# A cross-attention and feed-forward kernel on one core: smaller first loads, other PSUM banks for two kinds of job, and transposes of the identity in the first wait

## The chip, the cores and the metric

The kernel runs on one core of a Trainium2 chip. The metric is the device time of one execution in microseconds; three executions of the kernel before took 653.92, 655.74 and 655.85 us. TensorE (PE) multiplies and transposes, writing into eight PSUM banks of 128 x 512 fp32. ScalarE (ACT), VectorE (DVE) and GpSimd (POOL) convert and move data; SyncE (SP) issues the DMAs. Each engine works through its own queue of instructions in order and waits on semaphores for the others.

## The reference

Four sublayers, each added to the residual `x` (2 batches x 256 tokens x 512), after a layer norm `n(.)`:

```
x = x + fake_quant(n(x)) @ fake_quant(ctx)           # ctx: 2 x 512 x 512, 8-bit steps
x = x + ffn(n(x))        # inter = x c1^T c2^T; per block of 32 rows the argmax picks a row of w1, w2
x = x + attention(n(x), kv = ctx)                    # 32 query heads, 8 key/value heads of 128
x = x + routed_lora(n(x))                            # 8 experts, the best one, rank 16
```

The keys and values are `ctx @ Wkv + bkv` (1024 context rows, 512 deep, 8 heads of 128 for each). All products that need fp32 precision are made of three products of a high and a low part.

## The kernel before, in words

**High and low parts.** An operand is kept as `hi` (a rounded copy, made by ScalarE) and `lo` (the rest, `raw - hi`, made by VectorE, for some weights by POOL). `mm3` issues hi x hi, hi x lo and lo x hi (lines 317 to 319) into one bank. A product over 512 deep is four `mm3`, that is 12 matmuls of 128x512.

**The setup stage** covers roughly the first 100 us. The context comes as 8 tiles of 128 rows (`ctx_raw`). TensorE transposes each in four 128x128 pieces into a PSUM bank (`setup_job("ctx", i)`, line 514), ScalarE copies it out (`context_high`, L956) and VectorE subtracts (`context_low`, L1307), which makes `ctxT`. The same pattern serves the biases, `c1`, four pieces of `c2` (L527, `c2_high`, `c2_together`), the quantised `x` (`xq`) and column sums of the quantised context (`col`). The tuple `SETUP` lists these jobs in order, and job n writes bank 2 + n % 2. A job waits until the job two before it has been read: `freed_by(n - 2)` is a semaphore with a count.

**Values and keys.** `KV` lists the projections: eight of the first half of the values (`("v", 0, i)`, one for each context tile), eight of keys of groups 0 to 3, eight of the second half of the values, eight of keys of groups 4 to 7. The first 24 alternate between banks 0 and 1, and each waits for the evacuation of the one two before it (`kv_read`, and `kv_low` for the first ten, whose low part VectorE takes from the bank). `evacuate` is ScalarE's copy; `v_low` and `k_low` are VectorE's subtractions.

**Order of TensorE.** Written out by hand (from line 663): context tiles 0 and 1, a transpose of the four quantisation scalars, value 0; then for each i: tile i + 1, value i (the bias transpose ahead of value 7); `c1`, key product (0, 0), c2 pieces 0 and 1, key (0, 1), c2 pieces 2 and 3, key (1, 0), and then `xq`, `col` and quantised products between keys. A value i needs `context_low(i)` and, in value 0, the low part of the value weights, quarter by quarter (`wv_lo`).

**Order of the others.** SP issues, in this order: tiles 0 and 1 (512 KB), the four quarters of the value weights (256 KB each), tiles 2 and 3 (512 KB), `x` (2 x 512 KB), tiles 4 to 7 (1024 KB), key weights (1024 KB), then small ones. ScalarE converts tiles 0 and 1, then the weights, then evacuates value i after converting tile i + 1. VectorE spreads the scalars, takes the low parts of tiles 0 and 1, copies the scalars, takes the low parts of the weights, then alternates between low parts, the first layer norm of `x`, its scaling, clipping and rounding (`x_scale`, `x_clip`, `x_round`), and clipping and rounding of the context (`context_quantised(i)` does tiles i and i + 1). POOL scales the context tiles (L430), which waits for `scales_ready`, and takes low parts of key weights (L423) and of the second half of the value weights (L419).

After the setup come the feed-forward stage in 7 chunks and the attention over 8 groups, both loops whose instructions the change does not touch.

Of the kernel before, what the change touches and what calls it, by code (L numbers as in the profile page):

```python
# [12 lines left out]
P = 128  # L13
# [29 lines left out]

SETUP = (("ctx", 0), ("ctx", 1), ("ctx", 2), ("ctx", 3), ("ctx", 4), ("ctx", 5), ("ctx", 6), ("ctx", 7), ("bias",), ("c1",),
         ("c2", 0), ("c2", 1), ("c2", 2), ("c2", 3), ("xq", 0), ("xq", 1), ("col", 0), ("xq", 2), ("xq", 3), ("col", 1))

# [6 lines left out]
KV_BANKS = (0, 1) * 12 + (5, 6, 7, 4) + (0, 1, 2, 3)  # L53
# [3 lines left out]
CTX_LOADS = ((0, 2), (2, 4), (4, 8))  # L57
# [5 lines left out]
def xattn_ffn_kernel(nc: bass.Bass, x_in, ctx_in, s1_in, z1_in, s2_in, z2_in, c1_in, c2_in, w1_in, w2_in,  # L63
                     wq_in, bq_in, wkv_in, bkv_in, wo_in, bo_in, route_in, a_in, bw_in, out):
    with ExitStack() as ctx:
# [212 lines left out]
        def setup_bank(n):  # L278
            return bank[2 + n % 2][:, :]

        def freed_by(n):

            by_vector = SETUP[n][0] in BY_VECTOR
            count = sum((job[0] in BY_VECTOR) == by_vector for job in SETUP[:n + 1])
            return (setup_low if by_vector else setup_read), count

# [38 lines left out]
        def _(sp):  # L325
# [7 lines left out]
            ctx_tiles(1)  # L333
            for b in range(BATCH):
                sp.dma_start(x[:, 2 * b:2 * b + 2, :], x_rows[:, 2 * b:2 * b + 2, :]).then_inc(ld_x[b], 16)
            ctx_tiles(2)
# [166 lines left out]
        def _(pe):  # L503
            def setup_job(*job):
                n = SETUP.index(job)
                if n >= 2:

                    pe.wait_ge(*freed_by(n - 2))
# [15 lines left out]
                elif kind == "c2":  # L524
                    pe.wait_ge(c2_spread, 4)
# [13 lines left out]
            def quantised_product(t):  # L539
                pe.wait_ge(*freed_by(SETUP.index(("xq", t))))  # L540
                pe.wait_ge(ctx_quant, MT * (t // 2 + 1))
# [5 lines left out]
            def project(*job):  # L547

                n = KV.index(job)
                if 2 <= n < 24:  # L550
                    pe.wait_ge(kv_read, n - 1)
                    if n - 2 < KV_SPLIT:
                        pe.wait_ge(kv_low, n - 1)
                if job[0] == "v":
                    half, i = job[1:]
                    pe.wait_ge(setup_low, i + 1)
                    for kk in range(KD):
                        if half == 0:
# [105 lines left out]
            pe.wait_ge(pool_const, 2)  # L664
            setup_job("ctx", 0)
            setup_job("ctx", 1)
            pe.wait_ge(scal_spread, 1)
            nc.tensor.transpose(bank[4][:, 0:4], scal_rows[:, :], ident[0:4, 0:4]).then_inc(scal_turned, 1)
            for i in range(NM):
                if 1 <= i < NM - 1:  # L670
                    setup_job("ctx", i + 1)
# [271 lines left out]
        def _(act):  # L943
# [89 lines left out]
            context_high(0)  # L1033
            context_high(1)
            value_weights_high(0)
            evacuate("v", 0, 0)
            for i in range(1, NM - 2):
                context_high(i + 1)
# [5 lines left out]
            context_high(NM - 1)  # L1044
# [215 lines left out]
        def _(dve):  # L1260
# [128 lines left out]

            dve.wait_ge(ld_scal, 64)  # L1390
            nc.vector.tensor_copy(scal_rows[:, :], scal_in[:, 0:1].to_broadcast([4, P])).then_inc(scal_spread, 1)
            context_low(0)
# [3 lines left out]
            for kk in range(KD):  # L1396
                value_weights_low(kk)
# [302 lines left out]
```

## Time and profile before

| | |
|---|---|
| median of three executions | 655.74 us |
| their range | 653.92 to 655.85 us |
| profiled execution | 653.54 us |
| its span, first to last instruction | 651.6 us |
| its mean granted TensorE clock | 0.997 |
| instructions | 9813 |

In the timelines `x4` means four instructions merged into a line, the time is from the start of the first to the end of the last, and the bracket holds the idle time ahead of them on that engine and what ended it. Matmuls are pipelined, so one begins before the last has ended, and the distance from start to start is what a matmul costs. A row that says `L317` is a line inside `mm3`; its operands tell the job.

### The profile page before, as it was taken

The numbers are of one execution on the slowest core, as the hardware profiler recorded it, in microseconds if no ns is written. First come the engines' busy times: TensorE is split into PE (matmuls) and PEld (weight loads), VectorE is DVE, ScalarE is ACT, GpSimd is POOL, SyncE is SP. The second block draws the span as 40 slices with busy tenths as digits, with TensorE's granted clock in tenths as the row PEclk, the third lists the DMA queues.
The fourth block names the chain that finished last, engine by engine and source line by source line (L and its number), as shares of the span: only waits on it lengthen the run. The fifth ranks groups of instructions, "written<-read, shape, count | busy, mean of one in ns | idle before, by whom it ended". The sixth has DMA issues, their size and how long they took to land.

```text
span 651.6 us, 9813 instructions
## 1 busy us (share of the span) xinstructions
PE 627.9 (96%) x3116; PEld 509.3 (78%) x3116; DVE 424.3 (65%) x928; ACT 339.4 (52%) x700; POOL 294.6 (45%) x260
## 2 busy tenths in 40 slices
PE   6989999999999899999999999999999999999997
PEld 5766888788888667887887887888788788788774
DVE  5883707686768386477378468458548648737855
ACT  3465323333333387377368448538528737735831
POOL 2430102212125097278268358448629727824800
PEclk9999999999999989999999999999999999999999
DMA  8303001322200300110110102012011011001201
GB/s 306 114 1 130 1 1 65 130 74 87 93 4 1 127 4 1 65 64 0 64 36 30 58 7 64 0 64 64 0 64 64 0 64 64 0 0 44 55 0 66
DMA packets 22220, 33.84 MB, mean 52 GB/s; under 512 B 5824, under 2 KB 6000, under 8 KB 22200
## 3 DMA queue, kind: packets, MB, share of 16 engines
q1 hardware_dynamic: 22192, 33.59, 15.4%
q8 instruction: 11, 0.18, 0.1%
q14 instruction: 9, 0.07, 0.0%
q10 hardware_dynamic: 8, 0.00, 0.0%
HBM read 32.53 MB, written 1.05 MB: 52 GB/s over the span
## 4 chain that ended last, share of the span: by engine, by line
PE 65%; issue 15%; DVE 8%; ACT 6%; POOL 5%; DMA 1%; POOLq 0%; DVEq 0%; ACTq 0%
PE bank L317 18%; PE bank L319 18%; PE bank L318 18%; PE bank L775 6%; POOL prob L462 3%; POOL wq_lo L453 2%; ACT prob L1157 2%; ACT probT_hi L1166 1%; ACT wo_hi L1136 1%; PE bank L588 1%; DVE o_lo L1563 1%; DVE probT_lo L1552 1%; DVE neg_max L1540 1%; DVE stats L1277 1%; POOL x L496 1%
## 5 line engine op out<-in xcount | busy, mean ns | idle before, releaser
L462 POOL TENSOR_TENSOR prob<-prob,exp_inv 128x512 f32<-128x512 f32 x128 | 133.3, 1042 | 93.9 <-DVE exp_inv L1547 93.3
L1157 ACT ACTIVATE prob<-bank,neg_bias 128x512 f32<-128x512 f32 x128 | 88.8, 694 | 70.6 <-DVE neg_bias L1542 69.9
L1552 DVE TENSOR_TENSOR probT_lo<-bank,probT_hi 128x512 fp32r<-128x512 f32 x128 | 87.8, 686 | 18.9 <-ACT probT_hi L1166 16.7
L1540 DVE TENSOR_REDUCE neg_max<-bank 128x1 f32<-128x512 f32 x128 | 87.6, 685 | 2.3
L1166 ACT CAST probT_hi<-bank 128x512 fp32r<-128x512 f32 x128 | 75.1, 587 | 17.6 <-PE bank L775 15.3
L775 PEld LDWEIGHTS bank<-ident,prob 128*128 128x128 f32 x512 | 63.1, 140 | 25.0 <-POOL prob L462 9.0
L775 PE MATMUL bank<-ident,prob 128*128 128x128 f32 x512 | 77.7, 274 | 4.9 <-POOL prob L462 4.0
L317 PE MATMUL bank<-probT_hi,v_hi 128*128 128x512 f32 x128 | 57.7, 451 | 3.2 <-DVE probT_lo L1552 3.2
L1534 DVE SCALAR_TENSOR_TENSOR q_lo<-bank,bias_q,q_hi 128x512 fp32r<-128x512 f32 x32 | 24.0, 751 | 54.0 <-ACT q_hi L1142 54.0
L1142 ACT ACTIVATE q_hi<-bank,bias_q 128x512 fp32r<-128x512 f32 x32 | 22.1, 689 | 60.6 <-PE bank L319 48.9
L442 POOL TENSOR_TENSOR w_lo<-w_raw,w_hi 128x1024 fp32r<-128x1024 f32 x7 | 16.7, 2390 | 81.4 <-ACT w_hi L1102 81.4
L317 PE MATMUL bank<-wo_hi,o_hi 128*128 128x512 f32 x128 | 52.5, 410 | 0.7 <-issue 0.7
L317 PE MATMUL bank<-k_hi,q_hi 128*128 128x512 f32 x128 | 51.3, 400 | 0.0
L317 PE MATMUL bank<-xT_hi,wq_hi 128*128 128x512 f32 x128 | 50.8, 397 | 0.3 <-DVE xT_lo L1450 0.3
L319 PE MATMUL bank<-k_hi,q_lo 128*128 128x512 f32 x128 | 50.5, 394 | 0.0
L319 PE MATMUL bank<-probT_hi,v_lo 128*128 128x512 f32 x128 | 50.4, 393 | 0.0
L318 PE MATMUL bank<-k_lo,q_hi 128*128 128x512 f32 x128 | 50.3, 393 | 0.0
L318 PE MATMUL bank<-probT_lo,v_hi 128*128 128x512 f32 x128 | 50.3, 393 | 0.0
L319 PE MATMUL bank<-xT_hi,wq_lo 128*128 128x512 f32 x128 | 50.1, 391 | 0.0
L319 PE MATMUL bank<-wo_hi,o_lo 128*128 128x512 f32 x128 | 50.0, 391 | 0.0
L318 PE MATMUL bank<-wo_lo,o_hi 128*128 128x512 f32 x128 | 49.9, 390 | 0.0
L318 PE MATMUL bank<-xT_lo,wq_hi 128*128 128x512 f32 x128 | 49.9, 389 | 0.0
(199 smaller groups left out, 1413.1 us busy)
## 6 DMA issues: line engine op xcount, KB each, us to landing
wq_raw<-in_L_xattn_Wq_dram SPq DMA_DIRECT2D x32, 256.0 KB, 3.2
wo_raw<-in_L_xattn_Wo_dram SPq DMA_DIRECT2D x32, 256.0 KB, 3.3
w_raw<-in_L_ffn_w_dram SPq DMA_DIRECT2D x7, 512.0 KB, 3.3
w_raw<-in_L_ffn_w2t_dram SPq DMA_DIRECT2D x7, 512.0 KB, 3.2
wk_raw<-in_L_xattn_Wkv_dram SPq DMA_DIRECT2D x2, 1024.0 KB, 8.9
ctx_raw<-in_ctx_dram SPq DMA_DIRECT2D x2, 512.0 KB, 5.2
wv_raw<-in_L_xattn_Wkv_dram SPq DMA_DIRECT2D x4, 256.0 KB, 5.4
x<-in_x_dram SPq DMA_DIRECT2D x2, 512.0 KB, 8.2
```

The costliest lines, as they stand in the source:

```text
L317: nc.tensor.matmul(dst, left(0), right(0), start=start, stop=False)
L318: nc.tensor.matmul(dst, left(0), right(1), start=False, stop=False)
L319: return nc.tensor.matmul(dst, left(1), right(0), start=False, stop=stop)
L442: nc.gpsimd.tensor_tensor(w2[1][:, :, :], w2_raw[:, :, :], w2[0][:, :, :], ALU.subtract).then_inc(w2_lo, 1)
L462: nc.gpsimd.tensor_tensor(prob[:, u % 4, :], prob[:, u % 4, :], exp_inv[:, u:u + 1].to_broadcast([P, CTX]), ALU.mult).then_inc(prob_made, 1)
L775: ins = nc.tensor.transpose(bank[2 + u % 2][:, m * P:(m + 1) * P], prob[:, u % 4, m * P:(m + 1) * P], ident[:, :])
L1142: nc.scalar.activation(q[0][:, head, :], q_bank(s, head), ACT.Identity, bias=bias_q[:, head:head + 1]).then_inc(q_hi, 1)
L1157: nc.scalar.activation(prob[:, u % 4, :], s_bank(u), ACT.Exp, bias=neg_bias[:, u:u + 1], scale=SCALE, accum_out=exp_sum[:, u:u + 1]).then_ ...
L1166: nc.scalar.copy(probT[quad % 2][0][:, :, j * P:(j + 1) * P], bank[2 + u % 2][:, :].rearrange("p (m n) -> p m n", m=MT)).then_inc(pT_hi, 1)
L1534: nc.vector.scalar_tensor_tensor(q[1][:, head, :], q_bank(s, head), bias_q[:, head:head + 1], q[0][:, head, :], ALU.add, ALU.subtract).the ...
L1540: nc.vector.tensor_reduce(neg_max[:, u:u + 1], s_bank(u), AX_X, ALU.max, negate=True).then_inc(nb_made, 1)
L1552: nc.vector.tensor_tensor(probT[quad % 2][1][:, :, j * P:(j + 1) * P], bank[2 + u % 2][:, :].rearrange("p (m n) -> p m n", m=MT), probT[qu ...
```

## The change

The first load is cut in two (tile 0 alone; tile 1 after the second quarter of the value weights). Values go through banks 0, 1, 6 and 7, the c2 pieces through banks 4 to 7, and the waits follow the new tables: a job waits for the last job that used its bank (`last_of`). As c2 pieces 2 and 3 now use banks of the values, piece 0 waits for all eight values to be read. TensorE turns the identity 8 times ahead of tile 0 and 14 times after it, into bank 5; tile 1 is turned inside value 0, behind its first quarter, and each later tile one value earlier than before. ScalarE converts the value weights ahead of tile 1, and tile i + 2 ahead of value i's evacuation. VectorE takes the weights' low parts ahead of the scalars and tile 1, and two of the four context quantisations move behind parts of the keys and of c2.

```diff
+SETUP_BANKS = (2, 3, 2, 3, 2, 3, 2, 3, 2, 3, 4, 5, 6, 7, 2, 3, 2, 3, 2, 3)
-KV_BANKS = (0, 1) * 12 + (5, 6, 7, 4) + (0, 1, 2, 3)
+KV_BANKS = (0, 1, 6, 7) * 2 + (0, 1) * 8 + (5, 6, 7, 4) + (0, 1, 2, 3)
-CTX_LOADS = ((0, 2), (2, 4), (4, 8))
+CTX_LOADS = ((0, 1), (1, 2), (2, 4), (4, 8))
...
+        def last_of(banks, n):
+            return max((m for m in range(n) if banks[m] == banks[n]), default=None)
...
 (SP)
             for kk in range(KD):
                 sp.dma_start(wv_raw[:, kk, :], ...)
+                if kk == 1:
+                    ctx_tiles(1)
-            ctx_tiles(1)
+            ctx_tiles(2)
             for b in range(BATCH):
                 sp.dma_start(x[:, 2 * b:2 * b + 2, :], ...)
-            ctx_tiles(2)
+            ctx_tiles(3)
...
 (PE, setup_job)
-                if n >= 2:
-                    pe.wait_ge(*freed_by(n - 2))
+                if last_of(SETUP_BANKS, n) is not None:
+                    pe.wait_ge(*freed_by(last_of(SETUP_BANKS, n)))
...
                 elif kind == "c2":
+                    if job[1] == 0:
+                        pe.wait_ge(kv_read, NM)
+                        pe.wait_ge(kv_low, NM)
...
 (PE, quantised_product)
+                pe.wait_ge(*freed_by(SETUP.index(("c2", t))))
...
 (PE, project)
-                if 2 <= n < 24:
-                    pe.wait_ge(kv_read, n - 1)
-                    if n - 2 < KV_SPLIT:
-                        pe.wait_ge(kv_low, n - 1)
+                if n < 24 and last_of(KV_BANKS, n) is not None:
+                    m = last_of(KV_BANKS, n)
+                    pe.wait_ge(kv_read, m + 1)
+                    if m < KV_SPLIT:
+                        pe.wait_ge(kv_low, m + 1)
...
                     for kk in range(KD):
+                        if kk == 1 and between is not None:
+                            between()
...
+            def turn_identity(times):
+                for _ in range(times):
+                    nc.tensor.transpose(bank[5][:, 0:P], ident[:, :], ident[:, :])
+
+            turn_identity(8)
             setup_job("ctx", 0)
-            setup_job("ctx", 1)
+            turn_identity(14)
+            project("v", 0, 0, between=lambda: setup_job("ctx", 1))
             pe.wait_ge(scal_spread, 1)
             nc.tensor.transpose(bank[4][:, 0:4], scal_rows[:, :], ident[0:4, 0:4]).then_inc(scal_turned, 1)
-            for i in range(NM):
-                if 1 <= i < NM - 1:
-                    setup_job("ctx", i + 1)
+            setup_job("ctx", 2)
+            for i in range(1, NM):
+                if i + 2 < NM:
+                    setup_job("ctx", i + 2)
...
 (ACT)
             context_high(0)
+            value_weights_high(0)
             context_high(1)
-            value_weights_high(0)
+            context_high(2)
             evacuate("v", 0, 0)
             for i in range(1, NM - 2):
-                context_high(i + 1)
+                context_high(i + 2)
                 evacuate("v", 0, i)
...
-            context_high(NM - 1)
...
 (DVE)
+            context_low(0)
+            for kk in range(KD):
+                value_weights_low(kk)
             dve.wait_ge(ld_scal, 64)
             nc.vector.tensor_copy(scal_rows[:, :], ...).then_inc(scal_spread, 1)
-            context_low(0)
             context_low(1)
             dve.wait_ge(scal_turned, 1)
             link(nc.vector.tensor_copy(scal[:, :], bank[4][:, 0:4]))
-            for kk in range(KD):
-                value_weights_low(kk)
...
             c1_low()
-            context_quantised(4)
             k_low(0)
             c2_together(0)
             c2_together(1)
-            context_quantised(6)
             k_low(1)
+            context_quantised(4)
             c2_together(2)
             c2_together(3)
+            context_quantised(6)
```

## Rows read from the trace of the kernel before

**Rows 1.** The page: busy time, share of the span and instructions.

```profile
PE 627.9 (96%) x3116; PEld 509.3 (78%) x3116; DVE 424.3 (65%) x928; ACT 339.4 (52%) x700; POOL 294.6 (45%) x260
```

**Rows 2.** The page: the chain that ended last, by engine.

```profile
PE 65%; issue 15%; DVE 8%; ACT 6%; POOL 5%; DMA 1%; POOLq 0%; DVEq 0%; ACTq 0%
```

**Rows 3.** Waits of TensorE: engine, line, releaser, us in total, times, longest.

```profile
PE bank L775 <- POOL prob L462: 4.0, 2, 3.8
...
PE bank L527 <- DVE c_stack L1328: 2.1, 2, 1.7
PE bank L317 <- DVE wv_lo L1303: 2.1, 1, 2.1
```

**Rows 4.** Stretches: us, busy PE, PEld, DVE, ACT, POOL (counts), PEclk, DMA share, GB/s.

```profile
2.00:14.00 12.00, 7.71 (x30) 6.31 (x31) 6.63 (x18) 6.07 (x11) 2.74 (x5) 1.00 1.00 337
50.00:109.00 59.00, 59.00 (x290) 46.44 (x289) 26.73 (x45) 22.36 (x44) 7.68 (x5) 1.00 0.16 54
228.00:232.00 4.00, 2.38 (x9) 1.56 (x10) 3.24 (x10) 3.61 (x10) 3.73 (x4) 0.73 0.03 12
```

**Rows 5.** Timeline of TensorE, 0 to 60 us: start, us, what.

```profile
4.20 1.94 PE L514 MATMUL bank<-ident,ctx_raw 128*128 128x128 f32 x8 [4.20 <-DMA ctx_raw<-in_ctx_dram]
...
8.99 0.63 PE L318 MATMUL bank<-wv_lo,ctxT_hi 128*128 128x512 f32 x1
...
12.40 0.39 PE L319 MATMUL bank<-wv_hi,ctxT_lo 128*128 128x512 f32 x1
12.63 0.60 PE L514 MATMUL bank<-ident,ctx_raw 128*128 128x128 f32 x4
12.98 0.47 PE L317 MATMUL bank<-wv_hi,ctxT_hi 128*128 128x512 f32 x1
...
19.05 0.60 PE L514 MATMUL bank<-ident,ctx_raw 128*128 128x128 f32 x4
...
25.46 0.60 PE L514 MATMUL bank<-ident,ctx_raw 128*128 128x128 f32 x4
26.26 0.47 PE L317 MATMUL bank<-wv_hi,ctxT_hi 128*128 128x512 f32 x1 [0.20 <-DVE v_lo L1312]
...
39.06 0.60 PE L527 MATMUL bank<-ident,c_rep 128*128 128x128 f32 x4
40.04 0.66 PE L527 MATMUL bank<-ident,c_rep 128*128 128x128 f32 x4 [0.38 <-DVE c1T_lo L1322]
...
43.06 0.39 PE L319 MATMUL bank<-ctxT_hi,wk_lo 128*128 128x512 f32 x1
45.19 0.66 PE L527 MATMUL bank<-ident,c_rep 128*128 128x128 f32 x4 [1.74 <-DVE c_stack L1328]
46.20 0.44 PE L527 MATMUL bank<-ident,c_rep 128*128 128x128 f32 x2 [0.36 <-DVE c_stack L1328]
```

**Rows 6.** The loads: a DMA issue with its landing, and its issue on SP.

```profile
ctx_raw<-in_ctx_dram SPq DMA_DIRECT2D x1, 1024.0 KB, 10.3
...
5.13 0.89 SPq L328 DMA_DIRECT2D ctx_raw<-in_ctx_dram  x1
```

**Rows 7.** Timeline of ScalarE, 0 to 60 us.

```profile
8.98 0.62 ACT L967 CAST wv_hi<-wv_raw 128x512 fp32r<-128x512 f32 x1 [0.50 <-DMA wv_raw<-in_L_xattn_Wkv_dram]
```

**Rows 8.** Timeline of VectorE, 0 to 60 us.

```profile
9.63 0.69 DVE L1303 TENSOR_TENSOR wv_lo<-wv_raw,wv_hi 128x512 fp32r<-128x512 f32 x1
...
22.46 2.90 DVE L1297 TENSOR_SCALAR xn<-x,moments,rstd 128x512 f32<-128x512 f32 x4
...
29.68 2.22 DVE L1339 TENSOR_SCALAR xn<-xn 128x512 f32<-128x512 f32 x4
...
39.90 2.91 DVE L1349 TENSOR_SCALAR ctx_raw<-ctx_raw 128x512 f32<-128x512 f32 x2
42.73 0.75 DVE L1353 TENSOR_SCALAR ctx_q<-ctx_raw 128x512 bf16<-128x512 f32 x2
```

**Rows 9.** Timeline of POOL, 0 to 60 us.

```profile
37.29 5.23 POOL L419 TENSOR_TENSOR wv_lo<-wv_raw,wv_hi 128x512 fp32r<-128x512 f32 x4 [5.67 <-ACT wv_hi L967]
```

More of the change, by code:

```diff
@@ L278, in setup_bank @@
         def setup_bank(n):
-            return bank[2 + n % 2][:, :]
+            return bank[SETUP_BANKS[n]][:, :]
         def freed_by(n):
@@ L545, in quantised_product, with project @@
                 ins.then_inc(ab_made, 1)
-            def project(*job):
+            def project(*job, between=None):
                 n = KV.index(job)
-                if 2 <= n < 24:
-                    pe.wait_ge(kv_read, n - 1)
-                    if n - 2 < KV_SPLIT:
-                        pe.wait_ge(kv_low, n - 1)
+                if n < 24 and last_of(KV_BANKS, n) is not None:
[3 more added lines that the diff above has]
+                        pe.wait_ge(kv_low, m + 1)
                 if job[0] == "v":
```

## The prediction

> **What bounds the kernel now.** I read the busy shares first: TensorE is busy for 627.9 of the 651.6 us span and the others for at most 424.3 [rows 1], so an edit pays only where it starts TensorE earlier. The chain that ended last agrees: 65% of it is TensorE and 15% issue [rows 2]. Then who TensorE waited for [rows 3]: 2.1 us for the low part of the value weights, 2.1 for the c2 stack, and 4.0 for a row of probabilities, almost all of it one wait at 229 us. The first two lie ahead of 47 us, where all of this change lies. From 50 to 109 us TensorE is busy throughout [rows 4], so what is won ahead of that is kept if no other engine is late there.
>
> The timeline of TensorE shows three more losses: 4.2 us for the first context load, and two kinds that no wait names. A 128x512 product lasts 0.63 us at 8.99 and is followed by the next 0.42 later; at 12.40 it lasts 0.39 and is followed 0.23 later (12.63) [rows 5]. The ratio is that of the 1.2 and 2.4 GHz levels, though the granted clock of this stretch is given as 1.00 [rows 4]. The pace changed at 11.3, after 2.9 us of unbroken products; ahead of them the engine had stood still for 2.1 us [rows 3]. And between transposes and the next product of values 5 and 6 lies a gap: the transposes at 25.46 take 0.35 us of the engine before the product behind them can start (12.63 to 12.98 where nothing waits), yet that product starts at 26.26 [rows 5], 0.45 late. The same happens once more, at 29.86.
>
> **Times.** I work from the profiled execution: 653.54 us, 1.94 around the span of 651.6. The median of three is 655.74, which is 2.20 more.
>
> **Term 1, the first loads and the 22 turned identities: 0.75 us.** Before, context tiles 0 and 1 come as one 512 KB load, and TensorE starts at 4.20 when it has landed [rows 5]. After, tile 0 comes alone. Eight identities start at about 1.9, when the second constant is ready, and 8 transposes took 1.94 us [rows 5], so they end near 3.7. Half the load should be there; tile 0 is turned from 3.7 instead of from 4.2. That gain of 0.5 is hidden: the products wait for the value weights. Their last quarter reaches ScalarE at 8.98 [rows 7] and is ready from VectorE at 10.24 (9.63 + 0.61 to the next instruction) [rows 8]. Nothing makes it earlier: of the bytes ahead of it one half megabyte is only reordered, and SP issues it 0.5 later. So the fourth part of value 0 starts at 10.3 instead of 11.95, and the first three parts fit before it. This is what the change does: before, with the weights landed, TensorE was behind because it ran at 0.42 per product. The 14 further identities keep it at work from 1.9 to 6.1 (at 0.11 each if the speed has doubled by then) or 7.4 (at 0.21), against the 2.9 us of work that it took before; I take the double speed from then on. Should it stay slow until 8.7, parts one and two end 0.3 later and the rest still meets the weights: 0.3 at most.
>
> Value 0 then ends at 11.0 instead of 12.63, 1.65 earlier. The scalars' transpose (0.1), tile 2, tile 3 (0.35 each) and value 1 (12 x 0.23) end at 14.6. Now comes a wait that was hidden: the new order turns tile 4 before value 2, the old one tile 3. Tile 4 is in the 1 MB load issued at 5.13, landing 10.3 later, at 15.43 [rows 6]. The bytes ahead of it are the same, so I keep 15.45. TensorE stands still for 0.9, with value 2 and everything else queued behind the transpose. With 0.35 for tile 4 and 2.76 for the products value 2 ends at 18.6. Before, it ended at 19.05, and tile 4 was still to turn (19.05, plus 0.35) [rows 5]. Like with like: 19.40 - 18.6 = 0.75. Bounds: 1.65 if the tail of the loads is there by 14.5, and -0.25 if it lands 1 us later than before.
>
> From 2 to 14 us the DMA engines are full whatever the size of each load, and move 337 GB/s [rows 4]. The Trainium skill (DMA: Bandwidth & Descriptors, Measured) speaks against the split: batch to 1 MiB or more for at least 75% of peak. By the rule term 1 would shrink or turn into a loss; by the row, where 256 KB loads stand in one queue with larger ones, it would not, and I stay with the row.
>
> **Term 2, values in four banks: 0.9 us.** Values used banks 0 and 1; value 5 waited until value 3 had been read by ScalarE and VectorE. With banks 0, 1, 6, 7 it waits for value 1. That removes 0.45 twice [rows 5]. What is late next is the context's low part, which each value needs from VectorE. There VectorE normalises x from 22.46 in 2.90 us [rows 8] and only then comes to tile 5's low part. That chain starts when value 2 is evacuated: 3.4 us after value 2's end (19.05 to 22.46). At the least it moves 0.45 with value 2 (to 22.0). But before, tile 4's low part stood inside it, waiting for ScalarE; now tile 4 is converted ahead of value 2's evacuation, and the root follows directly: I get xn from 20.6. Tile 5's low part then ends at 24.1, tile 6's at 27.7, tile 7's at 30.6. TensorE wants them at 25.5, 28.3 and 31.3. The least slack is 0.6. At the late end of the chain tile 6 is 0.9 late and the term is 0. So 0 to 0.9; I take 0.9, as two conversions leave the chain.
>
> **Term 3, c2 in four banks: 3.0 us.** Before, pieces of c2 went through banks 2 and 3. Piece 0 starts at 39.06 and takes 0.44; piece 1 starts at 40.04, 0.54 late. Piece 2 could start at 43.29 (43.06 + 0.23) and starts at 45.19, 1.90 late. Piece 3 starts at 46.20, 0.57 late (piece 2 takes 0.44) [rows 5]. Together 3.01. With banks 4 to 7 none waits for another piece. The added waits (all eight values read and their low parts made) are behind v_low 7, whose end was 37.1 before and which I have at 35.3, against 37.3 when piece 0 is wanted. Queued behind them are piece 0 and the key products. Next late would be the low parts of keys 0, needed by key 1's banks. VectorE made both behind four contended context clips: two took 2.91 us from 39.90 [rows 8]. The new order puts them behind the key parts, so key low 0 is ready at 38.8 (wanted 41.7) and key low 1 at 42.6 (wanted 44.7). The ends of this term are 2.0, if the second is 1 us later than TensorE wants it with its 2 us of margin gone, and 3.0. I take 3.0.
>
> Then nothing in the trace is late: x in bf16 is ready by 32, the context's last quarter at about 48 against column sums at 59, the quantised product now also waits for c2's piece of its bank, made 10 us earlier. The key weights (ScalarE, then POOL) hang on key products and move along.
>
> **Sum.** 0.75 + 0.9 + 3.0 = 4.65. Span 647.0, and 653.54 - 4.65 = 648.9 for an execution like the profiled one. With the median's 2.2 on top it would be 651.1. The rows do not show what differed in the two executions near 655.8; the speed of the first products is one candidate, which this change takes off the path. I put half of it on top: 650.0.
>
> **Rivals.**
> 1. VectorE takes the place of the banks: term 2 is 0 and term 3 is 2.0, total 2.75: 651.9 by the same half. For it: VectorE releases nearly every wait ahead of 47 us [rows 3, 5]. Against: the slacks above. Chance 0.2.
> 2. The second slow stretch goes away. At 229 us TensorE stood still for 3.75 us, and from 228 to 232 the granted clock is 0.73 [rows 4], between the two levels; products took twice their time until 233, 3.4 us of it, so 1.7 lost. A start 4.65 us earlier may or may not meet that. If not: 648.3. The stop itself (ScalarE waits for query weights issued behind the last query product) stays. Chance 0.15.
> 3. Loads: tail 1 us late and the weights' last quarter as late: term 1 is -0.25, total 3.65: 651.0. Chance 0.1.
> 4. Slower: VectorE's clips and scales meet POOL. Two clips took 2.91 us while POOL subtracted weights from 37.29 [rows 9]; the next two instructions on the same tiles took 0.75 [rows 8], so each clip lost 1.08. POOL now scales tiles 5 to 7 from 27.6 instead of 28.2, over VectorE's x_clip, and its scalings start 1.1 us later, as the scalars wait for the weights. If all eight of x's scales and clips lost 1.08, VectorE would be 8.6 later, 8.0 after its slack: slower by 8.0 - 4.65 = 3.3, 658.0 counting from the median's half. It decides once 5.3 us are lost. Against it: x's four clips took 2.22 us together with the same neighbour [rows 8], 0.7 more than two by two at 0.75. Chance 0.05.
>
> The Trainium skill (SBUF — State Buffer, SBUF: two separate sides) makes this an exclusive lock: the loser waits for the whole instruction. By that each clip could lose at most one POOL instruction, 1.3 us.
>
> **How the numbers follow.** The forecast has 0.5, the rivals 0.2, 0.15, 0.1 and 0.05. 0.3% is 2.0 us, about what a measurement here tells from no change. The ends of the terms sum to 1.75 and 5.55, 7.25 with rival 2; with the median's offset of 0 to 2.2 that makes 646.3 to 654.0, of which I cut a little at each end: 646.8 to 653.4. Faster by over 0.3% (below 653.8): all but rival 4 and a tenth of the rest, 0.86; within: 0.10; slower: 0.04.
>
> **What would show it.** Right: the fourth part of value 0 at 10.3; TensorE idle some 0.9 ahead of tile 4 at 15.5; no wait before values 5 and 6; c2's pieces back to back; key 1 starting at 41.7 instead of 46.40; all later stages 4.65 earlier. Wrong: value weights landing after 9, products at 0.42 apart beyond 9 us, VectorE's low parts as a releaser at 25 to 31 us, or a wait in the 46 to 100 us stretch that was full before.

## The result and the profile after

The changed kernel takes 650.15 us (median of 7, 649.59 to 651.86), the kernel before 653.92 on the same chip (median of 7, 653.60 to 656.30). The ratio is 0.993, 95% interval 0.9912 to 0.9949: faster, by 3.8 us. On a second chip the same two kernels gave 649.76 and 656.38, ratio 0.9909 (0.9893 to 0.9926); the likely reason for the difference between 0.993 and 0.9909 stands with the experiments on c2. The profiled execution took 649.59 us with a span of 647.7, against 653.54 and 651.6.

The page: busy time, share of the span and instructions of each engine.

```profile
PE 629.7 (97%) x3138; PEld 512.0 (79%) x3138; DVE 423.6 (65%) x928; ACT 339.2 (52%) x700; POOL 293.7 (45%) x260
```

TensorE has 22 more instructions than in [rows 1], the turned identities, and 1.8 us more of busy time in a span that is 3.9 shorter. So waits went, not work.

TensorE's waits in it.

```profile
PE bank L802 <- POOL prob L470: 4.2, 2, 3.8
...
PE bank L323 <- DVE wv_lo L1330: 1.2, 1, 1.2
PE bank L522 <- DMA ctx_raw<-in_ctx_dram: 0.2, 1, 0.2
```

Against [rows 3], the c2 stack is no longer a releaser, and the low part of the value weights costs 1.2 instead of 2.1. The 4.2 us ahead of the first context load [rows 5] have become 1.9 ahead of the first identity. The stop for a row of probabilities is what it was.

The timeline of TensorE, 0 to 50 us, and the stop.

```profile
1.89 1.97 PE L686 MATMUL bank<-ident 128*128 128x128 f32 x8 [1.89 <-POOL ident_b L418]
...
4.50 2.73 PE L686 MATMUL bank<-ident 128*128 128x128 f32 x14
6.99 0.48 PE L323 MATMUL bank<-wv_hi,ctxT_hi 128*128 128x512 f32 x1
7.31 0.39 PE L324 MATMUL bank<-wv_lo,ctxT_hi 128*128 128x512 f32 x1
...
10.29 0.50 PE L323 MATMUL bank<-wv_hi,ctxT_hi 128*128 128x512 f32 x1 [1.21 <-DVE wv_lo L1330]
...
16.07 0.63 PE L522 MATMUL bank<-ident,ctx_raw 128*128 128x128 f32 x4 [0.20 <-DMA ctx_raw<-in_ctx_dram]
...
19.29 0.60 PE L522 MATMUL bank<-ident,ctx_raw 128*128 128x128 f32 x4
...
25.70 0.60 PE L522 MATMUL bank<-ident,ctx_raw 128*128 128x128 f32 x4
26.05 0.48 PE L323 MATMUL bank<-wv_hi,ctxT_hi 128*128 128x512 f32 x1
...
34.77 0.60 PE L531 MATMUL bank<-ident,c_rep 128*128 128x128 f32 x4
...
37.98 1.03 PE L539 MATMUL bank<-ident,c_rep 128*128 128x128 f32 x8
...
41.63 0.82 PE L539 MATMUL bank<-ident,c_rep 128*128 128x128 f32 x6
42.20 0.47 PE L323 MATMUL bank<-ctxT_hi,wk_hi 128*128 128x512 f32 x1
...
225.46 1.11 PE L802 MATMUL bank<-ident,prob 128*128 128x128 f32 x4 [3.77 <-POOL prob L470]
```

To be seen: the first product already has the full pace behind it (6.99, the second 0.32 later, the others 0.23 apart). Then comes a new stop of 1.2 us in the middle of value 0. Behind the transposes at 25.70 the next product follows after 0.35, where before it took 0.80 [rows 5]. The pieces of c2 come in two groups without a gap. Key (1, 0) starts at 42.20; before it stood at 46.40, behind the last piece (46.20 in [rows 5] plus 0.20). That is 4.20 us.

What the terms became, each as a difference of like landmarks in the two timelines:

| | before | after | gained so far | this term | predicted |
|---|---|---|---|---|---|
| value 2 done, tile 4 turned | 19.40 | 19.29 | 0.11 | 0.11 | 0.75 |
| c1's transposes start | 35.84 | 34.77 | 1.07 | 0.96 | 0.9 |
| key (1, 0) starts | 46.40 | 42.20 | 4.20 | 3.13 | 3.0 |
| last product ahead of the stop | 225.22 | 221.30 | 3.92 | -0.28 | 0 |
| span | 651.6 | 647.7 | 3.9 | 0 | 0 |

The stop for a row of probabilities comes 3.91 us earlier and is as long as before, and from it to the end nothing is lost or won. The 0.28 goes in small steps: the shift is 4.21 at 114.16, 4.08 at 149.29 and 3.95 at 178.46, 0.02 to 0.05 at a time in a stretch without a wait. No row says why; it stays open.

The other engines, around the two places that decide. ScalarE, 4 to 12 us:

```profile
8.89 1.26 ACT L994 CAST wv_hi<-wv_raw 128x512 fp32r<-128x512 f32 x2 [1.62 <-DMA wv_raw<-in_L_xattn_Wkv_dram]
```

VectorE, 9 to 46 us:

```profile
9.54 1.33 DVE L1330 TENSOR_TENSOR wv_lo<-wv_raw,wv_hi 128x512 fp32r<-128x512 f32 x2 [1.54 <-ACT wv_hi L994]
...
18.61 0.68 DVE L1334 TENSOR_TENSOR ctxT_lo<-bank,ctxT_hi 128x512 fp32r<-128x512 f32 x1
...
21.38 1.92 DVE L1324 TENSOR_SCALAR xn<-x,moments,rstd 128x512 f32<-128x512 f32 x4
23.21 0.68 DVE L1334 TENSOR_TENSOR ctxT_lo<-bank,ctxT_hi 128x512 fp32r<-128x512 f32 x1
23.81 0.28 DVE L1339 TENSOR_TENSOR v_lo<-bank,v_hi 128x128 fp32r<-128x128 f32 x1
...
38.90 0.75 DVE L1344 SCALAR_TENSOR_TENSOR k_lo<-bank,bias_all,k_hi 128x512 fp32r<-128x512 f32 x1
...
42.55 0.75 DVE L1344 SCALAR_TENSOR_TENSOR k_lo<-bank,bias_all,k_hi 128x512 fp32r<-128x512 f32 x1 [0.48 <-ACT k_hi L1019]
43.21 1.80 DVE L1376 TENSOR_SCALAR ctx_raw<-ctx_raw 128x512 f32<-128x512 f32 x2
```

The third quarter of the value weights, not the fourth, is now what comes late: ScalarE waits for it until 8.89, and then has both. And xn starts 1.08 earlier and takes 1.92 instead of 2.90 [rows 8].

Two stretches, with the columns of [rows 4]:

```profile
2.00:14.00 12.00, 10.79 (x56) 9.32 (x57) 7.42 (x19) 6.31 (x12) 1.29 (x4) 1.00 0.98 336
...
220.00:240.00 20.00, 15.77 (x80) 12.30 (x79) 14.98 (x41) 15.40 (x36) 14.37 (x14) 0.91 0.17 54
```

The loads move as much as before (336 against 337 GB/s), and behind the stop the granted clock is still low for a while: 0.09 x 20 = 1.8 us lost.

### The profile page after: what moved, and what is told of

It reads as the page before. It is cut to its first block, busy times and chain, and to the rows that moved or that the text cites. A ratio compares the mean times of both kernels' runs of the same rounds, so it can differ in the third digit from the quotient of the medians.

```text
span 647.7 us, 9851 instructions
## 1 busy us (share of the span) xinstructions
PE 629.7 (97%) x3138; PEld 512.0 (79%) x3138; DVE 423.6 (65%) x928; ACT 339.2 (52%) x700; POOL 293.7 (45%) x260
## 3 DMA queue, kind: packets, MB, share of 16 engines
HBM read 32.53 MB, written 1.05 MB: 52 GB/s over the span
## 4 chain that ended last, share of the span: by engine, by line
PE 66%; issue 15%; POOL 6%; ACT 5%; DVE 4%; DMA 2%; SPq 1%; POOLq 0%; DVEq 0%; ACTq 0%
PE bank L323 19%; PE bank L325 18%; PE bank L324 18%; PE bank L802 6%; POOL prob L470 3%; POOL wq_lo L461 2%; ACT prob L1184 2%; DMA ctx_raw<-in_ctx_dram 2%; ACT probT_hi L1193 1%; ACT wo_hi L1163 1%; PE bank L606 1%; DVE o_lo L1590 1%; DVE probT_lo L1579 1%; DVE neg_max L1567 1%; POOL x L504 1%
## 6 DMA issues: line engine op xcount, KB each, us to landing
ctx_raw<-in_ctx_dram SPq DMA_DIRECT2D x1, 1024.0 KB, 10.2
```

## The experiments

Each starts from the changed kernel unless its heading says "in the kernel before". "Key (1, 0)" is the landmark above: 42.20 in the changed kernel. No identities, values in two banks, c2 in two banks and the old VectorE order ran beside the kernel before at 656.57 us; the identities alone, weights first, the repeat of the changed kernel and the late query weights beside 656.38; tile 4 early, the repeat of the kernel before, c2's part alone and both edits beside 656.02.

**No identities.**

```diff
-            turn_identity(8)
             setup_job("ctx", 0)
-            turn_identity(14)
             project("v", 0, 0, between=lambda: setup_job("ctx", 1))
```

> The changed kernel without its 22 turned identities. In the changed kernel the third quarter of the value weights is ready only at 10.29 us, so the first two quarters of value 0 have 3.3 us for what takes 1.8 at full speed. Theory A (the identities pay nothing here, the loads set the pace): quarters one and two run at 0.42 us per product from 6.7 us, the pace doubles about 2.9 us later as before, value 0 ends at 11.8 to 12.3, and key (1, 0) starts within 0.3 us of 42.20; time 0 to 0.3 us longer. Theory B (the doubled pace is what shortens value 0): TensorE stands still until 3.5 and again to 6.7, the pace is slow for quarters three and four too, value 0 ends at 13 to 13.5, key (1, 0) starts 1.0 to 1.5 us later.

Measured: 650.26 us (649.29 to 652.19), ratio 0.9916 (0.9897 to 0.9935), key (1, 0) at 41.92. The timeline of TensorE:

```profile
6.80 0.76 PE L323 MATMUL bank<-wv_hi,ctxT_hi 128*128 128x512 f32 x1 [2.09 <-DVE wv_lo L1328]
7.37 0.63 PE L324 MATMUL bank<-wv_lo,ctxT_hi 128*128 128x512 f32 x1
...
15.78 0.63 PE L522 MATMUL bank<-ident,ctx_raw 128*128 128x128 f32 x4 [0.17 <-DMA ctx_raw<-in_ctx_dram]
```

The first products run at the slow pace, as in the kernel before, and it costs nothing: they spend it where the changed kernel stands still for the third quarter. Tile 4 waits for its load at 15.78 all the same. In the changed kernel the 22 identities are worth nothing that these runs can show.

**The identities alone, in the kernel before.**

```diff
+            for _ in range(8):
+                nc.tensor.transpose(bank[5][:, 0:P], ident[:, :], ident[:, :])
             setup_job("ctx", 0)
             setup_job("ctx", 1)
...
+            for _ in range(10):
+                nc.tensor.transpose(bank[5][:, 0:P], ident[:, :], ident[:, :])
             for i in range(NM):
```

> The kernel before with turned identities alone: 8 ahead of context tile 0, 10 behind the transpose of the scalars. Loads, banks and orders as before. Theory A (in the kernel before the slow pace of value 0's first seven products is on the path, whereas the changed kernel is held by its loads, where the run without identities lost nothing): value 0 runs at 0.23 us per product from 8.4, ends at 11.2 when the last quarter of the weights is there, and everything behind it is 1.4 us earlier; key (1, 0) at 45.0 instead of 46.4, time 1.4 us shorter. Theory B (turned identities don't quicken the products, or the gain is lost in VectorE's chain before value 5): value 0 still ends at 12.6, or value 5 still starts at 26.3; time unchanged.

Measured: 653.12 us (652.73 to 653.91), ratio 0.9951 (0.9934 to 0.9968). The timeline of TensorE:

```profile
8.63 0.40 PE L318 MATMUL bank<-wv_lo,ctxT_hi 128*128 128x512 f32 x1
...
11.17 0.60 PE L514 MATMUL bank<-ident,ctx_raw 128*128 128x128 f32 x4
...
17.58 0.60 PE L514 MATMUL bank<-ident,ctx_raw 128*128 128x128 f32 x4
...
24.82 0.47 PE L317 MATMUL bank<-wv_hi,ctxT_hi 128*128 128x512 f32 x1 [0.24 <-ACT v_hi L988]
...
44.72 0.44 PE L527 MATMUL bank<-ident,c_rep 128*128 128x128 f32 x2 [0.36 <-DVE c_stack L1332]
```

Value 0 ends at 11.17 instead of 12.63, value 2 at 17.58 instead of 19.05, and the last piece of c2 starts 1.48 earlier. So the identities do what they say, 1.46 us, and keep it: with the old order of loads all four quarters of the weights are there, and tile 4 is not wanted before 17.58. In the changed kernel the same landmark (value 2 done, tile 4 turned) is at 19.29, here at 17.93. The new order of loads and tiles gives back 1.36 of the 1.46. The gaps ahead of values 5 and 6 are still there (24.82 and 28.42, 0.49 and 0.40 late). (By the medians it is 3.3 us faster. In the repeat of the kernel before, below, value 0 ends at 13.04, so against that one the identities are worth 1.9; the rest isn't settled.)

**Tile 4 ahead of the rest of its load, and the value weights ahead of tile 1.** Two kernels. The first, "tile 4 early", has only the first hunks:

```diff
-CTX_LOADS = ((0, 1), (1, 2), (2, 4), (4, 8))
+CTX_LOADS = ((0, 1), (1, 2), (2, 4), (4, 5), (5, 8))
...
             for b in range(BATCH):
                 sp.dma_start(x[:, 2 * b:2 * b + 2, :], ...)
-            ctx_tiles(3)
+                if b == 0:
+                    ctx_tiles(3)
+            ctx_tiles(4)
```

The second, "weights first", has these and two more: tile 1 is loaded behind the last quarter of the weights, and turned ahead of value 0's last quarter.

```diff
-                if kk == 1:
+                if kk == KD - 1:
                     ctx_tiles(1)
...
-                        if kk == 1 and between is not None:
+                        if kk == KD - 1 and between is not None:
```

> The changed kernel with tile 4 as a load of its own between the two halves of x, nothing else moved. Theory A (the wait for tile 4 is 0.35 us of TensorE and all of it goes): tile 4 is turned at 15.7 instead of 16.06, key (1, 0) at 41.85. Theory B (x's second half, now later, delays VectorE's normalisation and with it values 5 to 7): key (1, 0) at 42.2 or later, a wait for VectorE at 25 to 31 us.

> The changed kernel with two more moves of loads: tile 1 behind all four quarters of the value weights (and turned ahead of value 0's last quarter), tile 4 as a load of its own between the two halves of x, tiles 5 to 7 last. Theory A (term 1 fell short because the weights' third quarter landed 1.1 us later than before, and then tile 4 at 15.95): the third quarter lands 0.6 us earlier, value 0 ends at 11.1, tile 4 is there before value 1 ends, value 2 ends at 18.2 instead of 19.3; key (1, 0) at 41.1 and time 1.0 us shorter than the changed kernel's. Theory B (VectorE is now the next to be late): key (1, 0) stays at 42.2 with VectorE's low parts as the releaser ahead of a value at 25 to 31 us. Theory C (landing times don't follow the order of issue within a megabyte): third quarter still at 8.9.

Measured, tile 4 early: 649.45 us (648.88 to 650.61), ratio 0.9911 (0.9886 to 0.9936). Tile 4 no longer waits (15.10), key (1, 0) at 41.22. But in this run the third quarter also came earlier (its product starts at 9.68, not 10.29), so only part of the 0.98 us is the tile's. How little can be said from one profile is shown by the run with values in two banks, below: its loads are those of the changed kernel, and yet it turned tile 4 at 15.29 and started key (1, 0) at 41.38.

Weights first: 649.99 us (649.34 to 650.48), ratio 0.9902 (0.9886 to 0.9919), beside the changed kernel run again:

> The changed kernel itself, on the chip and beside the runs of the kernel before that the next three share. Expected as recorded: 3.8 us under the kernel before, key (1, 0) at 42.2 us.

which took 649.76 us (649.57 to 651.19). The timeline of TensorE, weights first:

```profile
9.50 0.50 PE L323 MATMUL bank<-wv_hi,ctxT_hi 128*128 128x512 f32 x1 [0.18 <-DVE wv_lo L1332]
...
15.56 0.60 PE L524 MATMUL bank<-ident,ctx_raw 128*128 128x128 f32 x4
```

The first wait is down to 0.18 and the second gone, and key (1, 0) starts at 41.65, 0.54 earlier than in the repeat (42.19). That is less than the 0.8 by which kernels with one and the same order of loads differ here (41.38 to 42.20), so a gain by this edit is not shown. The time shows none either: its median is 0.2 above the repeat's, within the spread of both. The span of this profile is 0.9 longer although it is 0.54 ahead at the keys; behind the stop the granted clock is 0.83 over 20 us, against 0.91 (the row stands with the last experiment).

**Values in two banks again.**

```diff
-KV_BANKS = (0, 1, 6, 7) * 2 + (0, 1) * 8 + (5, 6, 7, 4) + (0, 1, 2, 3)
+KV_BANKS = (0, 1) * 12 + (5, 6, 7, 4) + (0, 1, 2, 3)
```

> The changed kernel with the values back in banks 0 and 1. Theory A (my prediction's term 2: the bank was what values 5 and 6 waited for): 0.45 us of gap comes back ahead of values 5 and 6, key (1, 0) starts 0.9 us later, at 43.1. Theory B (the order is what paid: VectorE begins its normalisation 1.1 us earlier since tile 4's low part left its chain): VectorE has value 3's low part made at 24.0, wanted at 26.05, and value 4's at 27.6, wanted at 28.91; no gap, key (1, 0) at 42.2, time unchanged within 0.3 us.

Measured: 649.68 us (649.01 to 649.82), ratio 0.9898 (0.9882 to 0.9915). The timelines of TensorE and of VectorE:

```profile
15.29 0.63 PE L522 MATMUL bank<-ident,ctx_raw 128*128 128x128 f32 x4 [0.27 <-DMA ctx_raw<-in_ctx_dram]
...
18.50 0.60 PE L522 MATMUL bank<-ident,ctx_raw 128*128 128x128 f32 x4
...
24.90 0.60 PE L522 MATMUL bank<-ident,ctx_raw 128*128 128x128 f32 x4
```

```profile
20.59 1.92 DVE L1324 TENSOR_SCALAR xn<-x,moments,rstd 128x512 f32<-128x512 f32 x4
...
23.02 0.28 DVE L1339 TENSOR_TENSOR v_lo<-bank,v_hi 128x128 fp32r<-128x128 f32 x1
```

Nothing comes back: no gap ahead of values 5 and 6. Value 5 could start at 25.25, and the low part of value 3, for which two banks make it wait, was done at 23.2. In the kernel before it was done at 26.1, for a product wanted at 25.81. What moved it is the other half of the change. An earlier start alone is not enough: in the kernel before with identities, xn starts at 21.03, earlier than in the changed kernel (21.38), and still takes 2.89, and the gaps stay. Tile i + 2 is converted ahead of value i, so tile 4's low part (18.61 in the changed kernel) stands ahead of value 2's evacuation and no longer inside the chain that leads to xn: from the end of value 2 to xn it is 2.09 us (19.29 to 21.38) instead of 3.41 (19.05 to 22.46). And as xn then ends at 23.3, it is past before POOL subtracts a part of the key weights from 23.95; before, the two overlapped, and the same four instructions took 2.90 instead of 1.92. No run takes this order alone back.

**c2 in two banks again, and VectorE's old order again.**

```diff
-SETUP_BANKS = (2, 3, 2, 3, 2, 3, 2, 3, 2, 3, 4, 5, 6, 7, 2, 3, 2, 3, 2, 3)
+SETUP_BANKS = (2, 3) * 10
```

> The changed kernel with all setup jobs in banks 2 and 3 again. Theory A (my prediction's term 3: the banks are worth 3.0 us): key (1, 0) starts at 45.2. Theory B (VectorE's new order would free two banks nearly in time): piece 1 waits for c1's low part, made at 38.9, 0.5 us after piece 1 is wanted; pieces 2 and 3 find c2's low parts 0 and 1 made at 41 and 42, when they are wanted: 0 to 0.1 more. Key (1, 0) at 42.7 to 42.8, time 0.5 us longer.

```diff
             c1_low()
+            context_quantised(4)
             k_low(0)
             c2_together(0)
             c2_together(1)
+            context_quantised(6)
             k_low(1)
-            context_quantised(4)
             c2_together(2)
             c2_together(3)
-            context_quantised(6)
```

> The changed kernel with the last two pairs of context clips and rounds back where they were (ahead of key low part 0, and ahead of key low part 1); all banks as changed. Theory A (banks alone carry the gain): no wait, key (1, 0) at 42.2. Theory B (the order is needed as well): the clips run over POOL's value weights from 38.9 and take 2.9 us as before, key low part 0 is made at 43.1, so key (1, 0) starts 0.9 us late, and key low part 1 at 47.3, so key (1, 1) is 1.2 later still: all stages behind it 2.1 us later.

Measured, two banks: 652.23 us (651.56 to 652.57), ratio 0.9933 (0.9916 to 0.9949). The timeline of TensorE:

```profile
38.94 0.66 PE L539 MATMUL bank<-ident,c_rep 128*128 128x128 f32 x4 [0.38 <-DVE c1T_lo L1349]
...
42.20 0.82 PE L539 MATMUL bank<-ident,c_rep 128*128 128x128 f32 x6
...
47.32 0.40 PE L526 MATMUL bank<-ident_b,x_q 128*128 128x128 bf16 x4 [1.55 <-DVE c_stack L1355]
```

Old order: 652.04 us (651.62 to 652.40), ratio 0.9935 (0.9919 to 0.9952). The timeline of TensorE:

```profile
41.57 0.81 PE L539 MATMUL bank<-ident,c_rep 128*128 128x128 f32 x6
43.11 0.47 PE L323 MATMUL bank<-ctxT_hi,wk_hi 128*128 128x512 f32 x1 [0.72 <-ACT k_hi L1019]
...
47.19 0.47 PE L323 MATMUL bank<-ctxT_hi,wk_hi 128*128 128x512 f32 x1 [0.83 <-ACT kst L1019]
```

With two banks and the new order the second pair of pieces comes without a wait: only 0.57 is lost. But then the quantised x's transposes, which need the bank of piece 2, come 1.72 late (45.60 to 47.32), as the new order has put piece 2's low part behind two clips. Neither expectation had that wait. With four banks and the old order the pieces come together, and the keys wait instead: key (1, 0) starts at 43.11, 0.97 behind the end of the pieces, and the next group 1.03 late (46.16 to 47.19), 2.0 together. The row names ScalarE, but ScalarE's part is done before VectorE's; k_lo began at 42.27 in this run, behind 2.91 us of clips, where it began at 38.90. This is what theory B expected. So either half alone leaves 2.0 to 2.3 of the 3.1 us unwon: the banks move the wait off the pieces, the order keeps it off the keys.

**Banks and order of c2 alone, in the kernel before,** beside the kernel before run again. Its edit is the two above the other way round, with the wait of each quantised product for its bank's piece.

> The kernel before itself. Its executions near 656 us have a granted clock of 0.995 where the profiled one, at 653.54, had 0.997. Theory A (a longer slow stretch behind the stop at 229 us): if this execution is one near 656, the stretch is 6.8 us instead of 3.4 and costs up to 1.7 more there, while key (1, 0) starts at 46.4 as before. Theory B (the pace of the first products doubles later in such executions): key (1, 0) starts at 47 to 48.1, the slow products reaching into value 1, up to 1.7 us more. Both may hold.

> The kernel before with the c2 part alone: pieces in banks 4 to 7, their waits, and VectorE's new order of the last two pairs of clips. Loads, identities, value banks and orders of TensorE and ScalarE as before. Theory A (the c2 part is worth its 3.1 us whatever comes ahead of it): everything to 39.06 us unchanged, the waits of 0.4, 1.7 and 0.4 ahead of c2's pieces gone, key (1, 0) 3.0 earlier than in the kernel before. Theory B (key low part 1 or the value's last low part, made at 37.1, is late): a new wait of 0.5 us or more between 39 and 47 us, gain 2.5 or less. Time 3 us or 2.5 us shorter.

Measured: 655.62 us (654.03 to 656.57) for the repeat, and 651.13 (650.79 to 651.53) with c2's part, ratio 0.9931 (0.9908 to 0.9954). Key (1, 0) starts at 43.64 instead of 46.93: 3.29. Yet the time falls by 4.5. The timeline of TensorE in the repeat, and the stretches of it from 44 and from 224 us (us, busy PE, PEld, DVE, ACT, POOL, PEclk, DMA share, GB/s):

```profile
45.57 0.66 PE L527 MATMUL bank<-ident,c_rep 128*128 128x128 f32 x4 [1.75 <-DVE c_stack L1328]
46.59 0.69 PE L527 MATMUL bank<-ident,c_rep 128*128 128x128 f32 x2 [0.36 <-DVE c_stack L1328]
46.93 0.78 PE L317 MATMUL bank<-ctxT_hi,wk_hi 128*128 128x512 f32 x1
47.51 0.63 PE L318 MATMUL bank<-ctxT_lo,wk_hi 128*128 128x512 f32 x1
...
51.04 0.40 PE L518 MATMUL bank<-ident_b,x_q 128*128 128x128 bf16 x4
```

```profile
44.00:50.00 6.00, 4.07 (x14) 3.20 (x15) 6.00 (x10) 2.72 (x4) 1.27 (x1) 0.72 0.00 1
...
224.00:244.00 20.00, 16.17 (x75) 12.79 (x74) 13.77 (x37) 13.94 (x33) 13.76 (x13) 0.83 0.17 54
```

Behind the waits for the c2 stack the products go at the lower of the clock's two levels (0.42 apart) until 49.6, which the profile read for the prediction did not have. A granted clock of 0.72 over 6 us says 0.28 x 6 = 1.7 us, but part of that fell into the waits. By start times it cost 1.4: the transposes behind key (1, 0) start at 51.04, 1.80 later than the 49.24 of the first profile, and of these 0.38 were there at piece 2 already (45.57 against 45.19). The 3.3 at the key and the 1.3 behind it make 4.6, against the 4.5 of the medians. The identities-alone run has the same stretch with 0.72, the first profile of the kernel before has 1.00: two of the three profiles with these waits show it.

How often it comes can only be inferred. Of the kernel before's 35 executions beside and among these experiments, 28 had a mean granted clock of 0.995 (654.95 to 657.00 us), 5 of 0.992 and only 2 the 0.997 of its first profile (653.68 and 654.03). By the profiles 0.997 stands for one stretch of 3.4 us at the lower level (the first profile of the kernel before), 0.995 for two (the identities alone) and 0.992 for three (the repeat). The mean doesn't say where they lie, and the changed kernel, which has no waits at c2, had 0.995 or 0.994 in 6 of its 11 executions as well, probably for a doubled stretch behind the stop. But with c2's part in, all four executions of the kernel before were at 0.997. So the waits at c2 cost 3.1 us by themselves and 1.4 more through the clock where the stretch comes, and it probably comes in most executions. That would also explain why the change gives 3.8 us on one chip and 6.6 on another: on the first, four of the seven executions of the kernel before lay between 653.6 and 653.92, where an execution without that stretch lies; that they had none is inferred from their times.

**Query weights later.** The stop at 225 us is not part of the change. ScalarE waits there for a query weight that SP issued at 219.90, and the exponentials are queued behind the cast. The edit moves ScalarE's four casts of a group's query weights from behind exponentials 0, 2, 4 and 6 to behind 2, 3, 5 and 7, and POOL's four low parts likewise.

```diff
-HIGH_WQ, LOW_WQ = (0, 2, 4, 6), (1, 3, 5, 7)
+HIGH_WQ, LOW_WQ = (2, 3, 5, 7), (3, 4, 6, 8)
```

> The changed kernel, in which ScalarE rounds the next group's query weights behind exponentials 2, 3, 5 and 7 instead of 0, 2, 4 and 6 (POOL's low parts behind 3, 4, 6, 8 instead of 1, 3, 5, 7). Theory A (the stop of TensorE at 221 to 225 us, 3.8 us, is ScalarE waiting at the head of its queue for weights issued only when the last query product is done, and the slow stretch of 3.4 us comes from that stop): exponential 1 runs before the weights land, TensorE stands still for under 1 us, the granted clock stays 1.00, time 3 to 5 us shorter. Theory B (the wait only moves to exponential 2 or 3): stop of 2 us or more at another unit, time within 1 us. Theory C (in the seven other groups the later weights delay the next group's queries): new waits of TensorE in the loop, time longer.

Measured: 648.00 us (647.54 to 648.26), ratio 0.9874 (0.9858 to 0.9891): 1.8 better than the repeat of the changed kernel. Its timeline there:

```profile
223.14 0.66 PE L802 MATMUL bank<-ident,prob 128*128 128x128 f32 x4 [1.77 <-POOL prob L470]
```

The stop is 2.0 us shorter, which is less than theory A expected (a stop under 1 us, 3 to 5 us in all) and more than theory B. What is left of it is the chain itself from the last product over maximum, exponential and normalised row.

**Both edits.** Weights first and the late query weights together.

> The changed kernel with the loads of weights_first and the later query weights of late_query_weights. Theory A (the two gains lie in different stages and add): key (1, 0) at 41.6, stop of TensorE behind the last query product 1.8 us, time 0.5 us under late_query_weights, 2.3 under the changed kernel. Theory B (the speed behind the stop decides): the gain of 0.5 is covered or doubled by a slow stretch that comes or stays away, so that time lies within 0.3 us of late_query_weights or 1 us under it.

Measured: 647.28 us (646.81 to 647.51), ratio 0.9870 (0.9847 to 0.9893): the lowest median here, though the ratio's interval covers that of the late query weights alone. The stretch behind the stop, in this kernel and then in weights first:

```profile
220.00:240.00 20.00, 16.57 (x90) 12.50 (x89) 16.77 (x45) 16.99 (x40) 16.73 (x16) 1.00 0.17 54
```

```profile
220.00:240.00 20.00, 15.62 (x74) 12.37 (x73) 14.62 (x38) 14.09 (x34) 14.16 (x13) 0.83 0.16 54
```

With the shorter stop no slow stretch follows in this run (1.00), and all four executions had a mean granted clock of 0.999 or 1.0. With the long stop it follows in all twelve profiles, for 3.4 us (0.91, so 1.8 us lost) or for twice that (0.83, three of the twelve), and which of the two varies from execution to execution. Late query weights alone still had 0.91 in its profile, but 0.999 and 1.0 in two of its four executions.

## Why the prediction was right, and where it was not

The time came out at 650.15 against 650.0, and the sum at 4.20 at the keys against 4.65. That the two times agree within 0.15 us is luck: from profile to profile the kernel won 3.95 us and not 4.65, which is 0.70 too much taken off, and the offset between profile and median was 0.56 and not 1.1, which is 0.54 too much put on. Against the median of 655.74 that the prediction had, 650.0 meant a gain of 5.7; measured on one chip it is 3.8. Step by step:

- **Term 1 was mis-sized: 0.11 instead of 0.75.** What decided is the landing of tile 4. It was to land at 15.45 because the bytes ahead of it are the same; it is issued at 5.75 instead of 5.13 and landed 10.2 later, at 15.95, so TensorE turned it at 16.07. That is 0.62 of the difference, and tile 4 and value 2 took another 0.11 more than reckoned (3.22 us instead of 3.11). The term's own sum has a slip: 15.45 + 0.35 + 2.76 is 18.56, and 19.40 less that is 0.84, not 0.75. A second number failed without a cost. The prediction said that the first three parts of value 0 fit ahead of the last quarter, taking the quarters' landings from [rows 7]. In fact ScalarE had the third only at 8.89: its part of value 0 starts at 10.29, value 0 ends at 11.79 and not 11.0. In the kernel before ScalarE cast three quarters in one go from 6.66. The bytes ahead of the third are the same as before, and SP issues it some 0.4 later; why it came 1.0 later than the 7.9 of that cast the rows don't say. So what stood still was not 0.9 in front of tile 4 but 1.2 in the middle of value 0 and 0.36 in front of tile 4. Without the late quarter there would have been a longer wait at the second place: tile 4 sets the end of value 2 whatever comes ahead of it, as no identities shows.
- **Term 1 is also less certain than one profile makes it look.** Seven profiled kernels have the same order of loads, and in them value 2 is done at 18.50, 19.01, 19.02, 19.24 and three times 19.29. Against 19.40 the term is then 0.11 to 0.90, and the kernel before itself had this landmark at 19.79 in its repeat.
- **The identities' mechanism was right and stood in the wrong sum.** They bring the pace (6.99, 0.23 apart) and are worth 1.46 in the kernel before. The prediction put them in one term with the loads, and so did not see that the loads and the new order of tiles take back 1.36 of it, by the first profile of the changed kernel.
- **The full queue, as argued.** 336 GB/s after, 337 before [rows 4]: 256 KB loads in a full queue cost no bandwidth here. What they cost was place in the queue. The rule of the Trainium skill (DMA: Bandwidth & Descriptors, Measured) that was weighed would have taken the loss from the rate; the rate did not move.
- **Term 2 had the right size (0.96 against 0.9) and the wrong cause.** The prediction gave it to the four banks and used the order only to show that VectorE would not be late. With two banks the gaps stay away, and with the identities alone they stay: neither the banks nor the earlier start removed them, which leaves the order. xn started at 21.38 and not 20.6, as value 2 ended 0.7 later than forecast, and the low parts of tiles 5, 6 and 7 ended at 23.8, 27.4 and 30.7, each ahead of its use at 26.05, 28.9 and 31.9.
- **Term 3 was right (3.13 against 3.0),** though key low 0 and key low 1 were begun at 38.90 and 42.55 and so ready at 39.6 and 43.2, later than the 38.8 and 42.6 of the forecast; they were wanted at 42.20 and 45.24. The term needs both of its halves, as the prediction had it. It left out what the waits do to the clock, 1.4 us where the slow stretch comes.
- **Half of the median's offset.** The speed of the first products was named as one candidate. It has a part, and not the main one. The repeat of the kernel before has a span 2.7 us longer than its first profile: TensorE starts 0.1 later, value 0 takes 4.52 us instead of 4.21, the slow stretch at c2 costs 1.4, and 0.9 more is lost behind 51 us, where the slow stretch behind the stop is twice as long (0.83). The changed kernel has 0.56 between its profiled execution and its median.
- **Rival 1** (VectorE in the place of the banks) did not happen; the wait that it names appears once either half of term 3 is taken away. **Rival 2** (no second slow stretch): not with this change, 0.91 over 20 us in both profiles; it happened in the kernel with both edits, when the stop itself became shorter. **Rival 3** (loads later) is the one that came part of the way: 0.5 us late at tile 4 and 1.0 at the third quarter, where it had 1.0 for the tail. **Rival 4** (clips against POOL): two clips took 1.80 beside a POOL instruction of 1.30, 1.05 lost, and x's four clips 2.55 instead of 2.22, all of it behind slack.

## What to carry to other kernels

When an edit brings the start of work forward, give each load its own line in the sum: when it is issued, behind which bytes, when it lands and when it is now wanted; the first wait removed uncovers the next landing. Price a bank by the instruction that frees it, not by the number of banks: once VectorE's order released the older values in time, two more banks changed nothing, while at c2 either half alone left 2.0 to 2.3 of the 3.1 us. And count a wait on TensorE twice, once for itself and once for what it may do to the clock behind it.

## What was unexpected of the hardware

- The lower clock level after short waits. Waits of 0.4, 1.75 and 0.36 us within 7 us were followed by 3.4 us at the lower level in two of three profiles, and not in the third, which was of the same kernel as one of the two. Behind a single stop of 3.8 us the lower level came in all twelve profiles, for 3.4 or 6.8 us; behind one of 1.8 us in one profile (0.91) and not in the other (1.00).
- The third quarter of the weights was there only at 8.89, 6.3 us after it was issued, and by the time that it was cast (9.5) the fourth was there too. And landings vary from run to run of the same loads: value 0 was done and the scalars' transpose followed at 11.02 in one run and 11.88 in another, and tile 4 was turned between 15.29 and 16.08.
- Four normalisations of 128x512 on VectorE took 1.92 us with POOL idle and 2.90 with one POOL subtraction of 1.38 us beside them: 1.0 lost, less than that one instruction. The Trainium skill (SBUF — State Buffer, SBUF: two separate sides) has the loser wait for the other's whole instruction; the trace agrees with that bound of one POOL instruction.
